# Two-layer cross-attention: activations split at 128 channels, with a shared visit for the 32 others and a new stage order

**Trace summary.** How to read it: one execution, slowest core, us unless ns; L and a number is a source line. 1 busy time by engine, 2 the same in 40 slices (tenths; PEclk the granted TensorE clock), 3 DMA queues, 4 the chain that set the end, 5 groups by cost and what they waited for, 6 DMA issues and landing times.

```text
span 459.9 us, 13617 instructions
## 1 busy us (share of the span) xinstructions
PE 423.6 (92%) x5196; PEld 248.5 (54%) x5196; DVE 305.8 (67%) x877; ACT 230.2 (50%) x515; POOL 185.3 (40%) x473
## 2 busy tenths in 40 slices
PE   8979788999999999999999994989999999999996
PEld 3424344555555555555555552555665656656664
DVE  1544556788778767877787672666776677867743
ACT  1623435544554455445554552355666675665552
POOL 0011026556664674566546653565422122311000
PEclk9985979999999999999999998899999999999998
DMA  8561725308225054080160017251643716537043
GB/s 213 108 96 45 96 47 99 66 16 127 58 58 82 28 99 64 8 126 6 47 90 1 5 40 95 57 77 46 90 93 49 123 52 85 102 47 120 3 135 96
DMA packets 27339, 33.31 MB, mean 72 GB/s; under 512 B 4648, under 2 KB 17804, under 8 KB 27276
## 3 DMA queue, kind: packets, MB, share of 16 engines
q1 hardware_dynamic: 26732, 31.40, 38.4%
q10 hardware_dynamic: 544, 1.05, 1.0%
HBM read 5.56 MB, written 2.62 MB: 18 GB/s over the span
## 4 chain that ended last, share of the span: by engine, by line
PE 61%; DVE 20%; DMA 7%; SPq 5%; issue 4%; POOL 2%; ACT 1%; DVEq 0%; POOLq 0%
PE ps L489 24%; PE ps L630 8%; DVE mx L965 8%; PE ps L558 6%; PE ps L586 6%; DVE wt L934 5%; DMA qs<-qp 5%; PE ps L664 4%; PE ps L733 3%; SPq L464 2%; PE ps L684 2%; SPq L473 2%; PE ps L714 2%; DVE ipraw L964 1%; DMA qs<-mt 1%
## 5 line engine op out<-in xcount | busy, mean ns | idle before, releaser
L853 ACT ACTIVATE pt<-ps 128x512 f32<-128x512 f32 x160 | 93.1, 596 | 52.0 <-PE ps L586 48.7
L965 DVE TENSOR_REDUCE mx<-ps 128x8 f32<-128x480 f32 (+3 forms) x192 | 105.8, 579 | 7.5 <-PE ps L558 7.2
L630 PE MATMUL ps<-pt,gram 64*32 64x256 f32 x1280 | 89.2, 396 | 0.2 <-ACT pt L853 0.2
L636 PE MATMUL ps<-pt,vb 64*32 64x256 f32 x640 | 87.9, 396 | 0.0
L605 PE MATMUL ps<-wt,cst 64*32 64x256 f32 x640 | 87.2, 392 | 0.4 <-issue 0.2
L558 PE MATMUL ps<-ks,qs 96*128 96x128 bf16 x640 | 60.4, 227 | 10.6 <-DMA qs<-qp 7.1
L489 PE MATMUL ps<-x,wq 80*80 80x512 f32 x128 | 62.6, 614 | 0.8 <-DVE mx L965 0.7
L558 PEld LDWEIGHTS ps<-ks,qs 96*128 96x128 bf16 x640 | 42.2, 100 | 39.0 <-issue 18.4
L586 PE MATMUL ps<-qs,ks 101*128 101x256 bf16 x320 | 60.2, 279 | 2.9 <-DMA qs<-mt 2.5
L934 DVE TENSOR_TENSOR wt<-ps,pt 128x512 f32<-128x512 f32 x80 | 54.1, 676 | 12.8 <-PE ps L630 12.8
L394 POOL TENSOR_TENSOR qp<-qr,qp 80x512 bf16<-80x512 f32 x28 | 32.4, 1156 | 57.2 <-ACT qp L838 57.2
(11 more groups left out here) (105 smaller groups left out, 717.1 us busy)
## 6 DMA issues: line engine op xcount, KB each, us to landing
qs<-qp SPq DMA_DIRECT2D x96, 160.0 KB, 5.4
ks<-kp SPq DMA_DIRECT2D x96, 80.0 KB, 2.7
x<-in_xT SPq DMA_DIRECT2D x8, 320.0 KB, 3.8
out_T<-x SPq DMA_DIRECT2D x15, 160.0 KB, 2.7
ca<-in_ctxT ACTq DMA_DIRECT2D x2, 512.0 KB, 7.1
qs<-mt SPq DMA_DIRECT2D x32, 20.0 KB
wk<-in_WK SPq DMA_DIRECT2D x2, 160.0 KB, 3.8
wv<-in_WV SPq DMA_DIRECT2D x2, 160.0 KB, 6.2
```

The costliest lines, as they stand in the source:

```text
L630: last = nc.tensor.matmul(ps[T * hh + 32 * m:T * hh + 32 * m + 32, bank, sub * S:(sub + 1) * S], gram[keys_of(hh), r, 32 * m:32 * m + 32], ...
L636: nc.tensor.matmul(region(pair, hh), vb[0][keys_of(hh), r, v0 + VW_COLS * sub:v0 + VW_COLS * (sub + 1)], pt[keys_of(hh), r, pair, :], star ...
L853: nc.scalar.activation(pt[:, g % 2, 2 * c:2 * c + 2, :].rearrange("p a b -> p (a b)"), ps[:, 2 + (g + c) % 2, :], ACT.Exp, scale=SCALE).th ...
L965: nc.vector.tensor_reduce(mx[:, tile, p0:p0 + np_, :], o[:, :, :, 0:nt], AX_X, ALU.max).then_inc(red_done, 1)
```

**Timings so far.**

| | us |
|---|---|
| three timed runs: lowest, median, highest | 458.98, 462.74, 464.75 |
| profiled execution: span from first to last instruction | 459.9 |
| TensorE busy | 423.6 |
| VectorE busy | 305.8 |
| ScalarE busy | 230.2 |
| GpSimd busy | 185.3 |

**Reference program.**

```python
# layer 0
q = heads(x @ W_q); k_t = heads(text @ W_k); v_t = heads(text @ W_v)     # text: the first 60 tokens
probs_t = softmax(q @ k_t.T * 8**-0.5);   text_out = probs_t @ v_t
fused = q @ k_ip.T * 8**-0.5 + 0.5 * (l2norm(probs_t @ text) @ l2norm(ip).T)  # ip: the last 4 tokens
ip_out = (softmax(fused) * spatial_mask) @ v_ip
x = (text_out + ip_out) @ W_out + b_out + x
# layer 1: the same text attention over 64 tokens, no prompts
x = softmax(q @ k.T * 8**-0.5) @ v @ Wo.T + bo + x
```

**Modification.**

**Split at 128.** x becomes xa, channels 0 to 127 on 128 partitions, and xb, the 32 others: xb holds, for eight batches at a time, four pairs of batches on four groups of 32 partitions. Query weights become wqa (128 rows) and wqb: four copies of the 32 left-over rows, copy n at partition group n and zeros elsewhere, so the second product of `q` takes all of xb and picks one pair. `q` still has two products of 512 columns.

**Output.** z is laid out as prompts' shares (80), a gap of 16 zeros, 160 channels: 256 columns, and zt keeps eight items. `y` makes only the first 128 output channels: two products of 256 columns, one bias add. The 32 others of eight items are made in one visit `yr`, after items 7, 15, 23, for six items after 29 and for two after 31; each pair has its own 32 output partitions. `yrsb` adds bias and xb, `outr` stores. wz keeps ten items; `wz` becomes a copy, as the left-over rows of W_out stand in wz already.

**Ring.** Weighted products wt: a ring of seven chunks in place of ten. `w` of chunk 2 waits for the sums of the item before.

**DMAs.** x in two DMAs per pair; xb and four copies of wqb for layer 0 on ScalarE's queue at the start, behind a memset by VectorE; late weights 25 DMAs in place of 14, layer 1's ten in place of three; stores of pairs of items, two DMAs each; four, three and one for the visits' results (28 in place of 17).

**Order.** All offsets are new, with 304 single ones in place of 29, and many banks. Steady layer 0: zt, q, y, vk, st.0, st.1, sc.0, vw, rd.0, st.2, sc.1, sc.2, rd.1, sc.3, sc.4, st.3, st.4, rd.2, ot.0, ot.1, rd.3, mt, rd.4 (vk on the bank of q as before, save for three items); VectorE does the fifth `w` after `vk`'s values instead of ahead of `qr`. Layer 1: q, mt, ot, y, pv.0, pv.1, pv.2 (of one item), sc.0, sc.1, st.0, st.1, sc.2, vk, st.2, sc.3, zt, sc.4, st.3, st.4. Between the layers SP issues queries 17 ahead of keys 16, and rd.2, st.3 and st.4 of item 15 stand ahead of the first scores of layer 1. In the start, layer 1's weights are issued after the first maxima, the late weights after the second ones as before. Six plain products `warm` are added in the first item's waits. At the end TensorE's list is zt, both halves, y, both halves, then the last yr; the last store waits behind that of the last visit.

```diff
-        x = sb("x", [HC, 2, ROWS])
+        xa = sb("xa", [128, ROWS])
+        xb = sb("xb", [128, 2, 2 * S])
-        wt = sb("wt", [128, 2, PAIRS, S])
+        wt = sb("wt", [128, W_RING, 2, S])
...
+W_RING = 7
+WZ_RING = 10
+REST_AT = (7, 15, 23, 29, 31)
+REST_PAIRS = ((0, 4), (0, 4), (0, 4), (0, 3), (3, 4))
+LATE = 25
+LATE1 = 10
...
+def rest_of_x(xT, group):
+    return xT[128 - HC:HC, 1, ROWS // 2 * group:ROWS // 2 * (group + 1)].rearrange("c (s n) -> s c n", s=4)
...
             def q(g, _):
-                accumulate(ps[0:HC, bank, :], [(wq[lay][:, h, half * HC:(half + 1) * HC], x[:, h, rows])
-                                               for h in range(2)], q_ps)
+                accumulate(ps[0:HC, bank, :], [(wqa[lay][:, cols], xa[:, 2 * S * pair:2 * S * pair + 2 * S]),
+                                               (wqb[lay][:, pair % 4, cols], xb[:, pair // 4, :])], q_ps)
...
+            def warm(g, n):
+                pe.wait_ge(w_in, 16)
+                bank = claim_bank(pe, "warm", g, n)
+                nc.tensor.matmul(ps[:, bank, 0:S], cst[:, C_ONE:C_ONE + 128], cst[:, 0:S], start=True, stop=True)
...
             def project_out(g, bank, lo, hi):
-                for mh in range(2):
-                    cols = slice(mh * HC, (mh + 1) * HC)
-                    if g // B == 0:
-                        ops = [(wo0[:, cols], zt[:, 0, lo:hi]), (wz[:, g % 2, cols], zt[0:Z1, 1, lo:hi])]
-                    else:
-                        ops = [(wo1[:, h, cols], zt[0:HC, h, lo:hi]) for h in range(2)]
-                    accumulate(ps[0:HC, bank, mh * S + lo:mh * S + hi], ops, y_ps if mh else None)
+                first = wz[:, g % WZ_RING, 0:128] if g // B == 0 else wz1[:, 0:128]
+                accumulate(ps[:, bank, lo:hi], [(wo[g // B][:, 0:128], zt[:, 1, g % G8, lo:hi]),
+                                                (first, zt[:, 0, g % G8, lo:hi])], y_ps)
+
+            def yr(g, _):
+                n = REST_AT.index(g)
+                pe.wait_ge(zt_sb, g + (2 if g == LAST else 1))
+                if g < B:
+                    pe.wait_ge(wz_made, g + 1)
+                bank = claim_bank(pe, "yr", g, 0)
+                parts = range(*REST_PAIRS[n])
+                for part in parts:
+                    nc.tensor.matmul(ps[REST * part:REST * (part + 1), bank, :], wo[g // B][:, 128:C],
+                                     zt[:, 1, 2 * part:2 * part + 2, :], start=True, stop=False, skip_group_check=True)
+                for b2 in range(2):
+                    for part in parts:
+                        b = 2 * part + b2
+                        first = wz[:, (g - 7 + b) % WZ_RING, 128:C] if g < B else wz1[:, 128:C]
+                        last = nc.tensor.matmul(ps[REST * part:REST * (part + 1), bank, b2 * S:(b2 + 1) * S], first,
+                                                zt[:, 0, b, :], start=False, stop=(b2 == 1), skip_group_check=True)
+                last.then_inc(yr_ps, 1)
...
             def ztev(g, _):
-                need(act, y_ps, g)
+                need(act, y_ps, g - G8)
+                need(act, yr_ps, (g // G8))
...
             def w(g, c):
+                elif c == 2:
+                    need(dve, out6_ps, g)
...
+            def yrsb(g, _):
+                n = REST_AT.index(g)
+                dve.wait_ge(yr_ps, n + 1)
+                rows = slice(REST * REST_PAIRS[n][0], REST * REST_PAIRS[n][1])
+                own = xb[rows, g % B // G8, :]
+                nc.vector.scalar_tensor_tensor(own, ps[rows, bank_of("yr", g, 0), :], bob[rows, g // B:g // B + 1], own,
+                                               ALU.add, ALU.add).then_inc(yr_sb, 1)
```

More of the change, by code:

```diff
@@ L36 @@
 Z1 = IP_ROW + H * N_IP
+ZIP = H * N_IP
+ZV = 96
+ZC = ZV + C
+G8 = 8
+REST = C - 128
 WARM_UP = 4
@@ L181, in runs @@
         return g in range(2, B, 2)
+    if what in ("yr", "yrsb", "outr"):
+        return g in REST_AT and (what != "outr" or g >= B)
+    if what == "outd":
+        return g >= B and (g % 2 == 1 or g == LAST - 1)
     if what in SPLITS:
@@ L204, in quadrants @@
         return (0, 1)
-    return {"mt": (0, 1, 2), "q": (0, 1, 2), "y": (0, 1, 2)}.get(what, (0, 1, 2, 3))
+    return {"mt": (0, 1, 2), "q": (0, 1, 2)}.get(what, (0, 1, 2, 3))
 def bank_users():
@@ L239, in xattn_kernel @@
         id16 = sb("id16", [128, 128], BF16)
-        wq = [sb(f"wq{n}", [HC, 2, C]) for n in range(2)]
+        wqa = [sb(f"wqa{n}", [128, C]) for n in range(2)]
+        wqb = [sb(f"wqb{n}", [128, 4, C]) for n in range(2)]
         wk = [sb(f"wk{n}", [128, KE, C]) for n in range(2)]
@@ L343, in claim_bank @@
             bank, before = plan[what, g, k]
-            for made, count in [wait for f in before for wait in consumed(f)]:
-                pe.wait_ge(made, count)
+            for made, count in [consumed_of(f) for f in before if f[0] != "warm"]:
+                pe.wait_ge(consumers[made], count)
             return bank
@@ new lines, in load_layer1 @@
+                load_wq(1, late1_in)
+                for part in range(4):
+                    rows = slice(REST * part, REST * part + REST)
+                    sp.dma_start(wqb[1][rows, part, :], WQ[1, 128 - HC:HC, 1]).then_inc(late1_in, 16)
+                sp.dma_start(wz1[ZV:128, :], WO1[0:REST, 0]).then_inc(late1_in, 16)
+                sp.dma_start(wo[1][0:HC - REST, :], WO1[REST:HC, 0]).then_inc(late1_in, 16)
+                sp.dma_start(wo[1][HC - REST:128, :], WO1[:, 1]).then_inc(late1_in, 16)
@@ L444, in load_late @@
-                sp.dma_start(bo[:, :, :], BO).then_inc(late_in, 16)
+                for slot in range(H):
+                    head = HEADS0[slot]
+                    j, b, first = head // 4, head % 4 // 2, 1 - head % 2
+                    if slot < 4:
+                        at = ZV + slot * D
+                        sp.dma_start(wz[at:at + D], heads_of(j, b, first).unsqueeze(1).broadcast_to([D, WZ_RING, C])
+                                     ).then_inc(late_in, 16)
+                    else:
+                        at = (slot - 4) * D
+                        sp.dma_start(wo[0][at:at + D, :], heads_of(j, b, first)).then_inc(late_in, 16)
@@ L694, in vw @@
                 bank = claim_bank(pe, "vw", g, 0)
-                accumulate(ps[0:Z1, bank, 0:C], [(vpb[:, g % 2, h, :], wop[:, h, :]) for h in range(2)], vw_ps)
+                accumulate(ps[0:ZIP, bank, 0:C], [(vpb[:, g % 2, h, :], wop[:, h, :]) for h in range(2)], vw_ps)
             def ot(g, tile):
@@ L731, in transpose_z @@
                 for tile in tiles_:
-                    for h, (lo, hi) in enumerate(((0, 128), (128, C + H * N_IP)) if g // B == 0 else ((0, HC), (HC, C))):
-                        last = nc.tensor.transpose(ps[0:hi - lo, bank, h * S + tile * 128:h * S + (tile + 1) * 128],
-                                                   z[:, g % 2, tile, lo:hi], ident)
+                    for h in range(2):
+                        last = nc.tensor.transpose(ps[:, bank, h * S + tile * 128:h * S + (tile + 1) * 128],
+                                                   z[:, g % 2, tile, h * 128:(h + 1) * 128], ident)
                 last.then_inc(zt_ps, 1)
@@ L767, in _ @@
                 act.dma_start(ca[:, :, cols], ctxT[:, :, cols]).then_inc(c_in[n], 16)
+                if n == 0:
+                    act.dma_start(xb[:, 0, :], rest_of_x(xT, 0)).then_inc(xb_in[0], 16)
+                    act.wait_ge(wqb_zeroed[0], 1)
+                    for part in range(4):
+                        rows = slice(REST * part, REST * part + REST)
+                        act.dma_start(wqb[0][rows, part, :], WQ[0, 128 - HC:HC, 1]).then_inc(x_in[0], 16)
             def keep_keys(layer, n, first):
```

293 lines of the change are left out of this document (186 added, 107 removed), and 81 rows, old and new, of tables (BANK_MOVED, FILL_BANK, MOVED, PE_AT).

**After the run.** New time over old: 0.9626, so faster.

The changed kernel takes 444.75 us (median of 4 runs, 443.85 to 447.25) where the kernel before, on the same chip, took 461.61 (458.98 to 464.75): a ratio of 0.9626, 95% interval 0.957 to 0.968, so 3.7% faster. A second set of runs, with 6 of after, gave 445.51 us and 0.9646 (0.960 to 0.969). Every ratio in this document is against runs of the kernel before on the same chip. The forecast was 450 us with a range of 436 to 461.

The account below looks back on a forecast made before the run. TensorE, busy 92% of the span, was taken as the bound. Start -2, layer 0 -2.5, between the layers -6.6, layer 1 -3.4 and end +1.7 sum to -12.8 on the 462.74 us median: forecast 450 us, range 436 to 461.

Parts of the forecast that it names:

- Output projection: Both layers: two 256-column products per batch instead of four, 0.87 us less each; five visits of 1.9 us, 9.5 us.
- Layer 0: Twelve batches gain 0.3 us each, key-value product still waiting for the residual; a visit costs 1.1: -2.5 us (-8.5 to +4.4).
- Start: Before steady layer 0: plain products fill TensorE's waits and raise its clock, against eleven more load issues: -2 us (-5.6 to +7).
- nearer to the row of the clock: Start: choosing -2 nearer the 5.6 us gain at full clock than the 7 us loss from late loads.
- Between the layers: Queries first 3, moved chunk 1.1, GpSimd wait 1.8, three output projections 2.6, less a visit 1.9: -6.6 us (-10 to -2).
- SP issues queries first, 3 us: Between the layers: issuing queries ahead of keys makes the last landing sooner, taken as 3 us (0 to 3.8).
- Layer 1 and the end: Layer 1: -10.4 saved, +1.9 visit, +5.1 waits for loads, -3.4 us; end: last visit and extra stores, +1.7 us.
- 13.7: Layer 1: TensorE's new distance in us from buffer release to first scores, against 14.84 needed; a 1.1 us wait per pair.
- A: Rival: waits don't come, TensorE's saving arrives whole; layer 0 and layer 1 give 8.5 us each; 439 us, chance 0.24.
- B: Rival: saving eaten by waits; layer 0 gains nothing, layer 1 gives 2, the end costs 2; 461 us, chance 0.20.
- C: Rival: new idle gaps bring TensorE's clock down, 2.9 us per fall, gain gone from five falls on; chance 0.06.
- D: Rival: the visits' products don't run abreast, 6.9 us for each of four visits; 469 us, chance 0.05.

Follow-up runs that it names:

- the other bank: Changed kernel with layer 0's key-value product on the bank that the batch's first weighted scores use later, not the query projection's: 441.78 us, 0.954.
- the doubled products: Changed kernel with both 256-column output products issued twice in each batch of layer 0: 454.76 us, 0.984.
- the last run: Changed kernel with key-value bank, query-load and end-order edits, plus ScalarE's left-over x and small weight loads behind the text's second half: 444.16 us, 0.960.
- the swap alone, undone: Changed kernel with the first layer 1 pair's key loads issued ahead of its query loads, as before the change: 447.56 us, 0.962.
- queries-first: Changed kernel with the first layer 1 pair's six query loads issued ahead of layer 0's last maxima: 442.39 us, 0.954.
- split-alone run: Changed kernel with the order, banks and moved stages of the kernel before, without plain products; channel split and ring of seven stay: 465.84 us, 1.008.

**Why the prediction was right, and where its terms were off.**

The sum was -12.8 us and the traces show -18.0. By its terms:

**Output projection.** Right: two products instead of four, a visit of 16 units in 1.93 us (predicted 1.9). By the ratio in the Trainium skill ("TensorE: Matmul & The Clock Gate", Part 3: Packing small matmuls), 2.38 times for three column groups, it would have been 2.2, an estimate; 16 x 0.433 / 1.93 is 3.6 abreast for four column groups, and here the trace shows more overlap than the page's ratio.

**Layer 0**, predicted -2.5: -2.1, with a period of 15.2 us (15.1 predicted) and a visit at 1.1. Right, and by the mechanism named, which the other bank showed: 5.1 us came at once when the wait was taken away. "VectorE needs 4.07 us" held as well: 4.06 in after, with the other bank and with the doubled products. The prediction took the start of that stretch as set by the bank; another bank moved it by 0.43 us a batch.

**Start**, predicted -2: -0.6 in the profile of after and -0.2 to +1 in the others with the plain products. The step that failed is "nearer to the row of the clock": the plain products bought nothing that can be measured. The first scores came 2.4 to 3.6 us later than before, and a stretch shorter by some 3 us behind them gave that back. How much of the delay is loads and how much the clock is open. For the load of the 32 left-over channels the prediction cited the Trainium skill ("DMA: Bandwidth & Descriptors", Why a DMA increments its semaphore by 16 and not by 1); no run shows whether that rule holds here. The 2.3 us estimated from the page's rate were not seen as a wait: in after the first projection waits for no load, and in the last run its wait ended with one of the small weight loads.

**Between the layers**, predicted -6.6: -8.6. The total is near by luck, as two terms in it were wrong. "SP issues queries first, 3 us": the swap alone, undone, made no difference that the times show, and the wait was 2.8 us instead of 1.8 to 2.7. What stands ahead of both, the last maxima, was the lock, as queries-first showed. The wait for GpSimd's shares, 1.8 us, did not lose its cause either: 1.7 stayed. The 5.6 us wait did fall to "near 2", as forecast: the first scores start 27.9 us after batch 17's projection instead of 29.7, and TensorE has about 2 us more to do until then. The term that I had left out is a fall of the clock that was already there. Before, the work behind the 5.6 us wait ran at 0.50 for 4 us:

```profile
285.47:287.47 2.00, 1.76 (x16) 1.57 (x17) 1.11 (x2) 0.00 (x0) 0.00 (x0) 0.50 0.00 0
287.47:289.47 2.00, 2.00 (x39) 1.07 (x36) 2.00 (x6) 0.00 (x0) 0.00 (x0) 0.50 0.00 0
```

So a shorter wait could also save that. In neither profile of after did a fall follow the first scores; the first has one ahead of them, from about 268.9 us, behind the 1.7 us wait for GpSimd's shares.

**Layer 1 and the end**, predicted -3.4 and +1.7, together -1.7: -6.7. This is where the error lies. TensorE's work fell by 9.6 us, predicted 15 x 0.87 - 2 x 1.9 = 9.2. Its idle time was to grow by 5.1 for the loads and 2.4 at the end, 7.5; it grew by 2.9. The split-alone run has the 7.5, but that is luck: only 2.0 of it are waits for queries, the rest ends with the residual, the stacked maxima and the visits. The path from the release of a pair's buffers to its first scores is as predicted (395.37 to 410.20, 14.83 us, against 14.84). The term that was mis-sized is TensorE's distance over that path, "13.7": in the last four pairs of after it was 14.2, 14.3, 14.5 and 13.75 before the wait began, so the waits were 0.64, 0.32, 0.34 and 1.08, 2.4 us in all instead of 5.1. In two of the four another wait lies inside the distance, 0.41 us for the stacked maxima and 1.03 ahead of a turning of the maxima. The rest may be the stages that moved, which the prediction "leaves out"; no run takes that apart. The end, 435.39 to 441.9, cost 1.4 more than before and not 2.4.

Of the rivals, A was wrong in layer 0 (2.1 us, not 8.5). For layer 1 and the end together its -6.8 is nearly what was measured: waits did come where it had none, and the end cost less than it had. B's outcome, about as before, is near what the split does in the old order. For C, five falls of the clock in mid-layer, there is nothing: 1.00 in both layers of both profiles. D fell with the 1.93 us.

**What to carry to other kernels.**

When a change removes work and reorders it too, measure the corners: here the work removed was worth 2.1% in one order and nothing in the other, where I had also placed the visits badly, and a forecast that takes the waits of the old order describes a kernel that is not being built. A wait on a shared bank is worth looking at from both sides: who stands behind the waiting instruction (here a copy, and VectorE behind it) tells whether another bank gains anything, and who used the new bank last tells whether it loses. An order on a DMA-issuing queue should be read back to the first instruction on it that waits: swapping the two behind it moved nothing, moving one ahead of it gained 0.9%.

**What the runs showed of the hardware that was not expected.**

The same wait of 1.8 to 1.9 us left TensorE's granted clock at 1.00 in one run and brought it to 0.50 for at least 6 us in another, with the same kernel up to that point; half of what the shorter waits between the layers are worth hangs on that.

One of four loads of 20 KB, issued from 8.61 us on behind 512 KB and 256 KB on ScalarE's queue, took 12.2 us to land and held the first projection until 22.18, while loads of 160 KB on SP's queue took 3.2 to 5.7 us in the median of each line in the same run. With the 256 KB and the four loads ahead of the second half of the text, the slowest of the four took 7.8 us.
